# One layer of attention and NF4 FFN on one core: the second weight chunk of a step, two score groups and SP's reads in another order

## The chip, the cores and the metric

The kernel runs on one core of a Trainium2 chip. The metric is the device time of one execution in microseconds. An execution uses TensorE (PE), VectorE (DVE), ScalarE (ACT), GpSimd (POOL), and the queue of SyncE (SP), which issues nearly all DMAs. Each has its own instruction order, written out by hand, and they are held together by semaphores.

## The reference

```
x = x + attention(layernorm(x))     # 2 sequences x 1024 tokens x 512; 32 query heads, 8 key/value heads of 128
                                    # causal, window of 64 tokens; projections wq, wk, wv, wo in float32
x = x + ffn(layernorm(x))           # silu(x Wg) * (x Wu), then Wd; 1792 hidden
                                    # Wg, Wu, Wd: 4-bit codes, NF4_CODE[q] * absmax per block of 64
```

All of it is float32 in the reference.

## The kernel before

**Numbers.** Every large product is made of float32r matmuls with each operand split in two: hi is the rounded value, lo the rest. A product is three matmuls (hi hi, hi lo, lo hi). ScalarE mostly makes hi, VectorE or GpSimd makes lo by a subtraction. So tiles come in pairs: xnT_hi and xnT_lo, qkv_hi and qkv_lo (the weights of one key/value group), wo_hi and wo_lo, pT_hi and pT_lo (the transposed probabilities), oT_hi and oT_lo (the attention's output).

**Steps.** The attention is 32 steps (STEPS): 2 sequences x 8 key/value groups x 2 halves of 512 tokens. An even step is the first half of a group, an odd one the second. Steps 2 to 13 and 18 to 29 are in loops, two steps an iteration; steps 0, 1, 14 to 17, 30 and 31 are written out since they carry extra work: normalising and transposing the tokens of the second sequence (14, 15), their variances (0, 1 and, for the FFN, 16, 17), the FFN's first tiles (30, 31). Behind the attention come seven pairs of FFN tiles.

**TensorE in step c (L1264 to L1339).** Score groups 0 and 1 (each 8 matmuls of 128 columns); output tiles 1 and 2 of step c - 1; scores 2; output tile 3 of step c - 1; scores 3; then, for step c + 1, the projections of values, keys and four queries (12 matmuls of 512 columns each, with the weights' lo part in the last four, L1201), and between them the products of probabilities and values `values(0..3)` of step c, with `outputs(i, c, 0)` ahead of the last. A score group waits until VectorE has added the mask to the group two before it, since they share a PSUM bank (L1284); at steps 0, 15 and 16 the first two wait for all xnT tiles of the sequence (L1281).

**VectorE in step c (L881 to L986).** `softmax(j)` adds the mask and takes the row maximum; ScalarE makes the exponentials; `recip(j)` the reciprocal of the row sums; GpSimd's `normalise(j)` multiplies (L482); `turn(j)` transposes 32 x 32 blocks (L928); SP writes the result to DRAM and reads it back in transposed order (`turn_write`, `turn_read`), ScalarE rounds it (pT_hi), VectorE takes the rest (`pT(j)`, L837), and `values(j)` can run. `oT(j)` is the difference for the attention's output (L837), `residual(c, k)` adds an output tile to the residual (L994). `turn_v` does with the next step's values what `turn` does with the probabilities (j = 4 in SP's names).

**Chunks.** The FFN weights are decoded beside the attention, two chunks of 128 x 256 a step. GpSimd makes eight lines of a chunk (`nf_lines`: L459, L460, L466, L475), VectorE combines them in `nf_least` (4 operations, L843 to L846), `nf_halves` (2, L853, L854) and `nf_scaled` (2, L860, L864), SP stores the result (`nf_store`) and loads codes and scales.

**GpSimd in two steps (L504).** Even step: four normalises, the second lines of the step before, four pieces of wo_lo (L445), the lines of chunk 0. Odd step: normalise 0 and 1, four pieces of qkv_lo for the next group (L437), normalise 2 and 3, the lines of chunk 1, the last two pieces of qkv_lo, lines of the odd step's chunk 0. TensorE's projections for the next even step wait piece by piece for qkv_lo (L1199). In the last two steps there are no lines; `first_wf` splits the first four pieces of the FFN's weights at the end (L491, L495), and `wf_down` two more.

**SP in step c (L296 to L322)** issues in a fixed order and waits at each: writes and reads of `turned`, the chunk's store and loads, the next weights.

The special steps give VectorE extra work at named points (`point("query3")`, `point("out0")` and others, L1046, L1061).

Of the kernel before, what the change touches and what calls it, by code (L numbers as in the profile page):

```python
# [27 lines left out]
SEQ_TILES = SEQ // P  # L28
# [68 lines left out]
def build(nc, x, w_qkv, w_o, codes, absmax, out):  # L97
    ctx = ExitStack()
    with ctx:
# [108 lines left out]
        def _(sp):  # L208
# [87 lines left out]
            def step(i, c, load=None, ahead=True, nf=True, nf_before=True):  # L296
# [5 lines left out]
                turn_read(i, c, 0)  # L302
                turn_write(i, c, 2)
                turn_read(i, c, 1)
                turn_write(i, c, 3)
                turn_read(i, c, 2)
                if ahead:
                    turn_write(i, c, 4)
                    turn_read(i, c, 4)
                if nf_before:  # L310
                    nf_store(i, c, -2)
                turn_read(i, c, 3)
# [78 lines left out]
        def _(pool):  # L391
# [112 lines left out]
            def iteration(i, it, nf=True):  # L504


                c = 2 * it
# [5 lines left out]
                if nf:  # L513
                    nf_lines(i, c, 0)
                normalise(i, c + 1, 0)
                normalise(i, c + 1, 1)
                if nf:
                    split_qkv(i, it + 1, 0, 4)
                normalise(i, c + 1, 2)
                normalise(i, c + 1, 3)  # L520
                if nf:
                    nf_lines(i, c, 1)
                    split_qkv(i, it + 1, 4, 6)
                    nf_lines(i, c + 1, 0)
                else:
                    first_wf(0, 4)
# [266 lines left out]
        def _(dve):  # L793
# [87 lines left out]
            def step(i, c, nf=True, ahead=True, extra={}):  # L881
# [71 lines left out]
                recip(1)  # L953
                turn(1)
                if not first:
                    residual(i, c - 1, 2)
                softmax(2)
                if not first:
                    residual(i, c - 1, 3)
                softmax(3)  # L960
                recip(2)
# [4 lines left out]
                if ahead:  # L966
                    turn_v(i, c + 1)
                point("keys")
                pT(0)
# [6 lines left out]
                chunk(1, nf_least)  # L976
# [3 lines left out]
                chunk(1, nf_halves, nf_scaled)  # L980
                pT(3)
                oT(2)
                point("query3")
                residual(i, c, 0)
                oT(3)
# [60 lines left out]
            def four(f, n, t):  # L1046

                return {"start": [(n, t), (n, t + 1)] if t == SEQ_TILES else [],
                        "query0": [(f, t), (n, t + 2)], "query1": [(f, t + 1), (n, t + 3)],
                        "query2": [(f, t + 2)], "out0": [(f, t + 3)],  # L1050
                        "query3": [(n, t + 4), (n, t + 5)] if t == SEQ_TILES else []}
# [96 lines left out]
        def _(pe):  # L1148
# [115 lines left out]
            def step(i, c, ahead=True, extra={}):  # L1264
# [11 lines left out]
                def scores(j):  # L1276
                    if j == 0:
                        pe.wait_ge(sem("qk_copied"), times(i, c, 5, 5))
                    if j < 2 and i is None and c in tiles_before:

                        pe.wait_ge(sem("xnT_split"), tiles_before[c])  # L1281
# [29 lines left out]
                if not first:  # L1311
                    outputs(i, c - 1, 1)
                    outputs(i, c - 1, 2)
                scores(2)
                if not first:
                    outputs(i, c - 1, 3)
                scores(3)
# [164 lines left out]
```

## Time and profile before

| what | value |
|---|---|
| median of 3 runs | 1620.64 us (1619.95 to 1621.42) |
| the profiled execution | 1619.32 us |
| its span, first to last instruction | 1617.7 us |
| mean granted clock of TensorE, share of full | 0.993 |
| busy: PE, DVE, ACT, POOL | 1575.0, 1146.6, 660.3, 854.3 us |
| instructions | 26600 |
| attention steps, from the first scores at 30.3 us to the FFN's first product at 1151.8 us | 32 |

PE's busy time is matmuls that overlap each other in the pipeline, so it shows where TensorE had something in flight, not that it ran at its peak. Rows of the timeline give start, duration, engine, line, operation and tiles, and in brackets the idle time of the engine just before and what ended it. The second is the one to read for a bottleneck, the distances between starts for the pace.

### The profile page before, as it was taken

How to read it: one execution, taken by the hardware profiler on the slowest of the kernel's cores; microseconds unless marked ns; L12 is line 12 of the kernel's file. 1: busy time of each engine (PE TensorE's matmuls, PEld its weight loads, DVE VectorE, ACT ScalarE, POOL GpSimd, SP SyncE). 2: the span in 40 equal slices, each digit the busy share in tenths (PEclk: the TensorE clock that was granted, in tenths of full speed). 3: DMA queues.
4: the chain of work that ended last, by engine and by line, in shares of the span. 5: the costliest groups of instructions: out<-in, count | busy, mean ns of one | idle time of the engine just before them, and what ended most of it. 6: DMA issues, size and time to landing. Idle time of an engine off the chain costs nothing.

```text
span 1617.7 us, 26600 instructions
## 1 busy us (share of the span) xinstructions
PE 1575.0 (97%) x7806; PEld 1326.7 (82%) x7806; DVE 1146.6 (71%) x1994; ACT 660.3 (41%) x1815; POOL 854.3 (53%) x1232
## 2 busy tenths in 40 slices
PE   8999999999999999999999999997999999999999
PEld 7788888888888788888888888886778888888887
DVE  5688778777777778878777877778646685774333
ACT  3554555555554554545555455554411120110110
POOL 4557556575655646574565755655016475573200
PEclk9999999999999999999999999998899999999999
DMA  5444544444544444454444454444102031121002
GB/s 205 154 146 152 173 136 157 140 154 145 167 154 137 144 135 149 134 164 156 148 147 149 151 167 138 161 135 138 56 0 72 31 93 58 39 81 43 0 0 104
DMA packets 182162, 194.67 MB, mean 120 GB/s; under 512 B 20192, under 2 KB 147168, under 8 KB 178016
## 3 DMA queue, kind: packets, MB, share of 16 engines
q1 hardware_dynamic: 172896, 178.33, 33.6%
q10 hardware_dynamic: 9216, 15.73, 4.3%
q8 instruction: 23, 0.38, 0.1%
q14 instruction: 27, 0.22, 0.0%
HBM read 121.11 MB, written 57.15 MB: 110 GB/s over the span
## 4 chain that ended last, share of the span: by engine, by line
PE 54%; issue 17%; POOL 15%; DVE 5%; SPq 4%; DMA 3%; ACT 1%; POOLq 0%; ACTq 0%; DVEq 0%
PE ps_r L1155 19%; PE ps_o L1155 12%; PE ps_s L1155 9%; POOL probs L482 4%; PE ps_r L1201 4%; PE ps_r L1196 4%; PE ps_r L1197 4%; POOL qkv_lo L437 4%; POOL nf_line L466 4%; SPq L293 3%; PE ps_s L1289 3%; DMA turn_dram<-turned 2%; POOL wo_lo L445 2%; DVE turned L928 1%; POOL nf_line L459 1%
## 5 line engine op out<-in xcount | busy, mean ns | idle before, releaser
L482 POOL TENSOR_TENSOR probs<-probs,rsum 128x512 f32<-128x512 f32 x128 | 133.2, 1040 | 390.4 <-DVE rsum L915 390.4
L1196 PE MATMUL ps_r<-xnT_hi,qkv_hi 128*128 128x512 f32 x764 | 302.4, 396 | 0.0
L1197 PE MATMUL ps_r<-xnT_lo,qkv_hi 128*128 128x512 f32 x764 | 298.5, 391 | 0.0
L655 ACT ACTIVATE probs<-probs,negmax 128x128 f32<-128x128 f32 x512 | 199.5, 391 | 184.2 <-DVE negmax L907 184.1
L466 POOL TENSOR_SCALAR nf_line<-nf_line 128x256 f32<-128x256 f32 x420 | 218.6, 521 | 26.3
L1201 PE MATMUL ps_r<-xnT_hi,qkv_lo 128*128 128x512 f32 x764 | 206.2, 392 | 2.4 <-POOL qkv_lo L437 2.4
L1155 PE MATMUL ps_r<-wo_hi,oT_hi 128*128 128x512 f32 x512 | 205.6, 401 | 0.0
L1155 PE MATMUL ps_r<-wo_hi,oT_lo 128*128 128x512 f32 x512 | 200.0, 391 | 0.0
L1155 PE MATMUL ps_r<-wo_lo,oT_hi 128*128 128x512 f32 x512 | 199.7, 390 | 0.0
L928 DVE STREAM_TRANSPOSE turned<-probs 128x512 f32<-128x512 f32 x128 | 91.1, 712 | 138.4 <-POOL probs L482 138.4
L760 ACT ACTIVATE silu_g<-ps_s 128x512 f32<-128x512 f32 x56 | 33.5, 599 | 342.7 <-PE ps_s L1155 342.7
L1201 PEld LDWEIGHTS ps_r<-xnT_hi,qkv_lo 128*128 128x128 f32 x764 | 142.3, 188 | 35.5 <-POOL qkv_lo L437 6.5
L1196 PEld LDWEIGHTS ps_r<-xnT_hi,qkv_hi 128*128 128x128 f32 x764 | 144.4, 189 | 26.9
L1197 PEld LDWEIGHTS ps_r<-xnT_lo,qkv_hi 128*128 128x128 f32 x764 | 144.2, 189 | 26.5
L491 POOL TENSOR_SCALAR qkv_hi<-w_raw 128x512 fp32r<-128x512 f32 x42 | 29.5, 702 | 205.6 <-PE ps_r L1155 127.0
L1289 PEld LDWEIGHTS ps_s<-kT,qT 128*128 128x128 f32 x1024 | 126.6, 191 | 11.3 <-issue 4.9
L1289 PE MATMUL ps_s<-kT,qT 128*128 128x128 f32 x1024 | 130.0, 275 | 5.4 <-DVE xnT_lo L817 4.5
L600 ACT ACTIVATE qT<-ps_r 128x512 f32<-128x512 f32 x128 | 76.0, 594 | 125.6 <-PE ps_r L1201 125.4
L837 DVE TENSOR_TENSOR oT_lo<-ps_o,oT_hi 128x512 fp32r<-128x512 f32 x128 | 87.7, 685 | 55.0 <-ACT oT_hi L559 54.6
L437 POOL TENSOR_TENSOR qkv_lo<-w_raw,qkv_hi 128x512 fp32r<-128x512 f32 x96 | 124.3, 1322 | 1.7
L1098 DVE TENSOR_TENSOR resid<-ps_o,resid 128x512 f32<-128x512 f32 x112 | 77.4, 691 | 65.8 <-PE ps_o L1155 65.3
L559 ACT ACTIVATE oT_hi<-ps_o 128x512 fp32r<-128x512 f32 x128 | 76.5, 598 | 113.0 <-PE ps_o L1155 108.7
(103 smaller groups left out, 3588.1 us busy)
## 6 DMA issues: line engine op xcount, KB each, us to landing
turn_dram<-turned SPq DMA_DIRECT2D x160, 256.0 KB, 2.1
pT_lo<-turn_dram SPq DMA_DIRECT2D x512, 64.0 KB, 2.0
w_raw<-w_qkv_dram SPq DMA_DIRECT2D x15, 1536.0 KB, 6.6
w_raw<-w_o_dram SPq DMA_DIRECT2D x16, 1024.0 KB, 5.3
vshift<-vtile ACTq DMA_DIRECT2D x48, 256.0 KB, 3.5
nf_q<-codes_dram SPq DMA_DIRECT2D x84, 128.0 KB, 2.7
nf_am<-absmax_dram SPq DMA_DIRECT2D x168, 64.0 KB, 2.7
w_ffn_dram<-nf_line SPq DMA_DIRECT2D x84, 128.0 KB, 1.8
```

The costliest lines, as they stand in the source:

```text
L437: pool.tensor_tensor(qkv_lo[:, cols], w_raw[:, cols], qkv_hi[:, cols].bitcast(F32), ALU.subtract).then_inc(sem("qkv_split"), 1)
L466: last = pool.tensor_scalar(L[j], {0: q, 7: L[3], 8: L[7]}[shift], slope, intercept, ALU.mult, ALU.add)
L482: pool.tensor_tensor(p, p, rsum[:, j, :, None].broadcast_to([P, 4, P]), ALU.mult).then_inc(sem("normalised"), 1)
L655: last = act.activation(probs[:, j, t, :], probs[:, j, t, :], ACT.Exp, bias=negmax[:, j % 2, t:t + 1], accum_out=rowsum[:, j, t:t + 1])
L837: return dve.tensor_tensor(lo, ps, hi.bitcast(F32), ALU.subtract)
L928: dve.transpose(turned_out(j % 2), probs[:, j].rearrange("p t k -> p (t k)")).then_inc(sem("p_turned"), 1)
L1098: dve.tensor_tensor(r, ps_o[t % 2][:], r, ALU.add).then_inc(sem("down_added"), 1)
L1155: last = pe.matmul(ps, s, m, start=(a == 0), stop=(a == n - 1))
L1196: pe.matmul(ps, part(qkv_hi, k), xnT_hi[:, k, toks], start=(k == 0), stop=False)
L1197: pe.matmul(ps, part(qkv_hi, k), xnT_lo[:, k, toks], start=False, stop=False)
L1201: last = pe.matmul(ps, part(qkv_lo, k), xnT_hi[:, k, toks], start=False, stop=(k == KC - 1))
L1289: last = pe.matmul(ps_s[j % 2][:, at:at + P], qT[:, g, 2 * j + b].rearrange("p h q -> p (h q)"), kT[:, u, keys], start=True, stop=True)
```

## The change

Five orders are changed, and one wait. No instruction is added or left out.

- VectorE: the second chunk of a step (4 + 2 + 2 operations), which was spread around pT(2), oT(1) and pT(3), stands whole behind oT(2): `nf_least` and `nf_halves` ahead of `residual(i, c, 0)`, `nf_scaled` behind it. softmax(2) goes ahead of turn(1), softmax(3) ahead of recip(2) and residual 3. The last xnT_lo tile of steps 14 and 15 moves from "out0" to "query3", ahead of the chunk.
- TensorE: scores 2 stand between output tiles 1 and 2, scores 3 between 2 and 3. At steps 0, 15 and 16 scores 0 wait for one xnT tile fewer.
- SP: read 1 ahead of write 2; read 3 ahead of read 4 and the store.
- GpSimd, last two steps: three pieces of the FFN's weights ahead of step 31's first normalise, the fourth between its second and third.

```diff
@@ SP, step
                 turn_read(i, c, 0)
+                turn_read(i, c, 1)
                 turn_write(i, c, 2)
-                turn_read(i, c, 1)
                 turn_write(i, c, 3)
                 turn_read(i, c, 2)
                 if ahead:
                     turn_write(i, c, 4)
+                turn_read(i, c, 3)
+                if ahead:
                     turn_read(i, c, 4)
                 if nf_before:
                     nf_store(i, c, -2)
-                turn_read(i, c, 3)
@@ GpSimd, iteration
                 if nf:
                     nf_lines(i, c, 0)
+                else:
+                    first_wf(0, 3)
                 normalise(i, c + 1, 0)
                 normalise(i, c + 1, 1)
                 if nf:
                     split_qkv(i, it + 1, 0, 4)
+                else:
+                    first_wf(3, 4)
                 normalise(i, c + 1, 2)
                 normalise(i, c + 1, 3)
...
-                else:
-                    first_wf(0, 4)
@@ VectorE, step
                 recip(1)
+                softmax(2)
                 turn(1)
                 if not first:
                     residual(i, c - 1, 2)
-                softmax(2)
+                softmax(3)
+                recip(2)
                 if not first:
                     residual(i, c - 1, 3)
-                softmax(3)
-                recip(2)
                 turn(2)
...
+                pT(0)
                 point("keys")
-                pT(0)
...
                 point("query1")
-                chunk(1, nf_least)
                 pT(2)
                 oT(1)
                 point("query2")
-                chunk(1, nf_halves, nf_scaled)
                 pT(3)
                 oT(2)
                 point("query3")
+                chunk(1, nf_least, nf_halves)
                 residual(i, c, 0)
+                chunk(1, nf_scaled)
                 oT(3)
@@ VectorE, four
-                        "query2": [(f, t + 2)], "out0": [(f, t + 3)],
-                        "query3": [(n, t + 4), (n, t + 5)] if t == SEQ_TILES else []}
+                        "query2": [(f, t + 2)],
+                        "query3": [(f, t + 3)] + ([(n, t + 4), (n, t + 5)] if t == SEQ_TILES else [])}
@@ TensorE, step
-                        pe.wait_ge(sem("xnT_split"), tiles_before[c])
+                        pe.wait_ge(sem("xnT_split"), tiles_before[c] - 1 + j)
...
-                if not first:
-                    outputs(i, c - 1, 1)
-                    outputs(i, c - 1, 2)
-                scores(2)
-                if not first:
-                    outputs(i, c - 1, 3)
-                scores(3)
+                for k in range(1, 4):
+                    if not first:
+                        outputs(i, c - 1, k)
+                    if k < 3:
+                        scores(k + 1)
```

## Rows read from the trace of the kernel before

**Rows 1.** The page, busy us of each engine, its share of the span, instructions.
```profile
PE 1575.0 (97%) x7806; PEld 1326.7 (82%) x7806; DVE 1146.6 (71%) x1994; ACT 660.3 (41%) x1815; POOL 854.3 (53%) x1232
```
**Rows 2.** Waits, whole span: who for whom, us, times, longest.
```profile
PE ps_o L1155 <- DVE pT_lo L837: 18.4, 16, 3.5
...
PEld ps_r L1201 <- POOL qkv_lo L437: 6.5, 14, 2.3
...
PE ps_s L1289 <- DVE xnT_lo L817: 4.5, 2, 2.4
```
**Rows 3.** Windows of steps 17, 18, 22, 30, 31: length, busy, clock, DMA share.
```profile
621.30:658.80 37.50, 35.62 (x179) 30.20 (x178) 30.98 (x59) 17.93 (x53) 22.57 (x32) 0.95 0.52 166
658.80:694.50 35.70, 33.98 (x178) 28.85 (x177) 30.07 (x51) 19.34 (x53) 19.09 (x26) 1.00 0.41 123
...
797.20:832.10 34.90, 34.02 (x178) 28.77 (x177) 27.81 (x47) 18.07 (x51) 19.29 (x27) 1.00 0.48 152
...
1072.40:1106.90 34.50, 34.01 (x179) 28.89 (x178) 27.37 (x49) 16.91 (x50) 14.78 (x18) 1.00 0.48 146
1106.90:1151.80 44.90, 35.74 (x174) 30.08 (x173) 34.43 (x57) 19.70 (x53) 16.83 (x16) 0.81 0.37 115
```
**Rows 4.** TensorE's timeline, steps 22 and 23: start, duration, instruction, idle before.
```profile
797.18 1.95 PE L1289 MATMUL ps_s<-kT,qT 128*128 128x128 f32 x16
...
819.85 0.28 PE L1155 MATMUL ps_o<-pT_hi,vshift 128*128 128x256 f32 x1
...
827.76 0.39 PE L1155 MATMUL ps_o<-pT_hi,vshift 128*128 128x256 f32 x1 [0.88 <-DVE pT_lo L837]
...
832.13 1.95 PE L1289 MATMUL ps_s<-kT,qT 128*128 128x128 f32 x16
...
866.00 1.95 PE L1289 MATMUL ps_s<-kT,qT 128*128 128x128 f32 x16
```
**Rows 5.** VectorE's timeline, step 22 and the start of 23.
```profile
812.83 0.42 DVE L844 TENSOR_TENSOR nf_line<-nf_line 128x256 f32<-128x256 f32 x1
...
821.47 0.69 DVE L837 TENSOR_TENSOR oT_lo<-ps_o,oT_hi 128x512 fp32r<-128x512 f32 x1 [1.30 <-ACT oT_hi L559]
...
823.96 1.52 DVE L845 SCALAR_TENSOR_TENSOR nf_line<-nf_line 128x256 f32<-128x256 f32 x1
826.83 0.88 DVE L837 TENSOR_TENSOR pT_lo<-pT_lo,pT_hi 128x512 fp32r<-128x512 f32 x1
...
828.76 0.61 DVE L854 TENSOR_TENSOR nf_line<-nf_line 128x256 f32<-128x256 f32 x1
...
833.57 0.68 DVE L901 TENSOR_TENSOR probs<-ps_s,mask 128x512 f32<-128x512 f32 x1
```
**Rows 6.** GpSimd's timeline, steps 22 and 23.
```profile
821.04 5.59 POOL L445 TENSOR_TENSOR wo_lo<-w_raw,wo_hi 128x512 fp32r<-128x512 f32 x4
...
828.63 2.88 POOL L466 TENSOR_SCALAR nf_line<-nf_line 128x256 f32<-128x256 f32 x5
...
839.08 1.04 POOL L482 TENSOR_TENSOR probs<-probs,rsum 128x512 f32<-128x512 f32 x1 [0.97 <-DVE rsum L915]
...
845.69 1.04 POOL L482 TENSOR_TENSOR probs<-probs,rsum 128x512 f32<-128x512 f32 x1 [0.58 <-DVE rsum L915]
...
856.01 2.72 POOL L437 TENSOR_TENSOR qkv_lo<-w_raw,qkv_hi 128x512 fp32r<-128x512 f32 x2
```
**Rows 7.** Timeline of step 17: VectorE, GpSimd, TensorE.
```profile
625.38 0.69 DVE L901 TENSOR_TENSOR probs<-ps_s,mask 128x512 f32<-128x512 f32 x1
...
647.04 2.92 POOL L437 TENSOR_TENSOR qkv_lo<-w_raw,qkv_hi 128x512 fp32r<-128x512 f32 x2
...
648.59 1.39 PE L1201 MATMUL ps_r<-xnT_hi,qkv_lo 128*128 128x512 f32 x4 [1.88 <-POOL qkv_lo L437]
```
**Rows 8.** VectorE's timeline: a variance in step 16, two differences in step 31.
```profile
620.98 0.68 DVE L796 BATCH_NORM_STATS2 stats<-resid 128x6 f32<-128x512 f32 x1
...
1127.53 2.78 DVE L837 TENSOR_TENSOR pT_lo<-pT_lo,pT_hi 128x512 fp32r<-128x512 f32 x2
```

## The prediction

> **What bounds the kernel now.** I read the busy shares of the page first (TensorE is busy 97% of the span [rows 1], so only its idle time or its clock can give time back), then the waits by releaser, then the length of every attention step, from one first score matmul to the next, and last the instructions of one even and one odd step. In the waits the reader is to see that TensorE's named idle time is small and mostly of two kinds: values products waiting for VectorE's pT_lo, and projections waiting for GpSimd's qkv_lo (14 weight loads, 0.5 us each) [rows 2]. In the step lengths: an even step of the loops takes 34.95 us and an odd one 33.87 [rows 4], at a granted clock of 1.00 [rows 3], the level of 2.4 GHz, so an even one idles 1.1 us and an odd one not at all. TensorE's floor is 33.85 us a step.
>
> The 1.1 us of the even step: the third values product starts at 827.76 after a wait of 0.88 for pT_lo [rows 4]. VectorE had the previous output difference at 821.47, but then ran four operations of the weight chunk, one of them shown at 1.52 us, and reached pT_lo only at 826.83 [rows 5]. They are long because GpSimd splits w_o there (four of 1.4 us, up to 826.6 [rows 6]); the same operation takes 0.42 where GpSimd is idle [rows 5].
>
> The odd step has no idle time, but no slack either: GpSimd starts the fifth piece of qkv_lo at 856.01, 23.9 us after the step's first score (832.13) [rows 4, 6], is through with it 1.35 us later, and TensorE comes to it then (the 14 short waits of rows 2). What sets that start: the first softmax, 833.57; recip, and the second normalise at 839.08 (5.5 later); four pieces of qkv_lo, 5.0 (from 840.1, its end, to the idle time of rows 6); the third normalise at 845.69, after 0.58 of waiting for a recip; and from there a fixed row of turn, four chunk operations, recip, fourth normalise and eight lines, 10.3, to 856.01 [rows 6].
>
> **The chunk behind the third output difference.** In an even step pT_lo for the third product now follows at 822.1 and takes 0.9 (1.74 at most by any row of L837 beside the w_o split); TensorE wants it at 826.75. The wait goes. There are 10 ordinary even steps (4 to 12 and 20 to 28), which have this length within 0.05: 10 x 1.1 = 11.0 gained. Step 16 has the same wait: 1.1. Step 30, at 34.5 [rows 3], has 0.6.
>
> What is late instead is the first softmax of the next step. I follow VectorE through the end of the even step at 797.18. Without the wait the third product starts at 826.8, and the next step's scores at 831.05 (832.13 less 1.08). Its oT_lo comes 1.6 after a values product starts (819.85 to 821.47 [rows 4, 5]): 828.4, and is out of the way by 829.0. Then eight chunk operations, all beside GpSimd's lines for the next chunk (828.63 and on [rows 6]): they follow each other by 0.53 there (828.23 to 828.76), with 0.12 more where one waits for the one before, so six take 3.3, to 832.3; residual 0.6, to 832.9; the two scaled ones 0.95, to 833.9; the last oT_lo 0.6; softmax at 834.5. That is 3.4 us after the scores start, where it is 1.4 now. VectorE's busy time does not grow; its order now puts 5 us of chunk ahead of the softmax.
>
> TensorE's third score group needs that mask. Today it comes after two output tiles, now after one: 1.8 + 2.7 = 4.5 us after the step's start. The mask is done at 3.4 + 0.7 = 4.1. No wait in an ordinary step, with 0.4 to spare.
>
> GpSimd pays in the odd step. Softmax to the second normalise 5.5, one operation 1.0, four pieces 5.0 (moving softmax 2 ahead of turn 1 changes nothing of that), then 10.3: the fifth piece starts 21.7 to 21.9 after softmax, that is 3.4 + 21.7 = 25.1 after the step's start, against 23.9: 1.2 later, and TensorE had at most 0.1 of slack. I take 1.3 us per odd step. One step of the kernel before shows this very case: step 17, where four variance pairs delay softmax to 625.38, 4.0 after the scores; the fifth piece starts at 647.04, 1.8 later than usual, and TensorE waits 1.88 [rows 7]. So the mechanism is measured, only its dose is an estimate. The bounds: if the chunk went at the 0.33 pace it has where GpSimd is idle (0.42 operations [rows 5]), softmax would be 1.6 earlier and the wait nil; if softmax came as late as in step 17, it is 1.9. Twelve ordinary odd steps (3 to 13, 19 to 29): 12 x 1.3 = 15.6 lost, bounds 0 and 23.
>
> A rule bears on this. The eight moved operations read two SBUF tensors each, and beside GpSimd they take 0.6 next to its single-input lines and 1.5 next to its two-input split [rows 5, 6]. The Trainium skill, GPSIMD Engine Reference (Specifications), says that GpSimd's SBUF interfaces are shared with VectorE and contended by VectorE instructions that read two SBUF inputs. By that rule alone the new place is no better than the old, since GpSimd runs in both; at the old place's 1.43 a piece, softmax would come 7 us later still, and 12 odd steps would lose 84 more. The row of the new place has 0.53, and by it the sum stands.
>
> **Scores between output tiles, softmax 2 and 3 earlier.** The four score groups and their matmuls are the same, with as many changes between kinds: 0 on TensorE. On VectorE softmax 2 fills the 1.2 idle us ahead of turn 1, and residual 3 the idle time ahead of turn 2. In even steps, where nothing stands between the normalises, that brings the fourth normalise about 1 us forward, which covers the late softmax: w_o's split, ended 0.9 us before TensorE needs it, ends no later. In odd steps the four pieces of qkv_lo swallow it. Worth 0 of itself; without it even steps would pay too.
>
> **Reads regrouped on SP.** Four issues of a read take 1.75 us. Read 1 now goes ahead of write 2; both are due before turn 2 is done. Read 3 stands ahead of read 4 and of the store of the chunk, so pT 3 lands 2 to 3 us earlier, and the store goes out 2 us later, still ahead of GpSimd's use of its buffer by some tenths. The second store and scales wait for VectorE until 833.9; behind them stand only the next codes and a write due at 839. 0; if the store's cover went, some tenths on GpSimd, which then idles to 837.06 anyway.
>
> **Special steps.** Steps 14 to 16: TensorE waits 4.5 us in two waits, the longer 2.4, at the starts of 15 and 16 for the xnT split [rows 2] that now stands ahead of the chunk (and each score waits for its own tile only): 4.5 gained. But two xn and the split (1.6) make step 15's softmax 5.0 late, and its third score waits 1.2; 0.3 more for step 16: net 3.0. Steps 2, 17 and 18: the step before each holds two pairs of variances (each pair 1.6; 0.7 for one bn_stats [rows 8]) around the chunk, so softmax starts 3.4 + 3.2 = 6.6 late, its mask is done at 7.3 against 4.5: a wait of 2.8. Steps 2 and 18 last 35.7 now [rows 3] and 36.65 then: 1.8 lost. Step 17: 2.8, and 1.6 for qkv_lo, 38.3 without a fall of the clock against 37.5 with one: 0.8 lost, 2.5 with one, 1.7 taken. Step 31 lasts 44.9 at a mean clock of 0.81 [rows 3]: VectorE's operations go slowly beside GpSimd's six pieces for the FFN (two pT_lo 2.78 instead of 1.4 [rows 8]). Three of the pieces now run before the step's first normalise, where GpSimd idles 10 us, and one between two normalises: 2.6 gained, 0.6 lost by a later softmax: 2.0 gained, bounds 4 gained and 1 lost.
>
> **Sum.** -11.0 - 1.1 - 0.6 - 3.0 + 1.8 + 1.7 - 2.0 + 15.6 = +1.4. The profiled execution took 1619.32 (span 1617.7 and 1.6 around it), 1.3 below the median of 1620.64. So 1622.0 against the median. What the FFN does is unchanged, it starts as much later or earlier as step 31 ends.
>
> **Rivals.** (1) Faster: the wait for the fifth piece stays under 0.6, since the chunk runs at the 0.33 pace or the chain from softmax has slack that I don't see. For it: GpSimd's lines have gaps. Against: they cover 826.7 to 832.6 whole. Its price: 15.6 less, 7 to 16 us, 1605 to 1614. (2) Slower, by the clock: step 17's wait of 1.88 is followed by matmuls at half the clock (four projections 1.39 instead of 1.07; the step's mean 0.95 [rows 3, 7]), 1.7 us in all; the wait of 2.4 ahead of scores was not. If the new waits reach 1.9, each can cost that too: 12 x (0.6 + 1.7) = 28, to 1649; with a third of them 1628 and up. It decides from a softmax 4.0 late on. (3) The chunk at the 1.43 pace by the rule above: 84 more, 1705; no row in the new place has it. (4) The change doesn't do it: pT_lo still late, since its read or ScalarE is late; both were done by 821.5 now. Then 11 more: 1633.
>
> **Numbers.** Forecast, 1615 to 1628 (the wait between 0.8 and 1.8): 0.53. Rival 1: 0.27. Rival 2: 0.16. Rival 3: 0.01. Rival 4: 0.03. Range 1608 to 1631. A measurement of this kernel tells about 0.2%, 3.2 us, from no change. Faster by more: all of rival 1 and a sixth of the forecast, 0.36. Slower by more: rivals 2 to 4 and a fifth of the forecast, 0.31. The same: 0.33.
>
> **What would show it.** Even steps at 33.85 with no wait for pT_lo; softmax 0 about 3.4 us after the first score; a wait of TensorE at L1201 for qkv_lo, about 1.3, in each odd step, which then lasts about 35.2; steps 2 and 18 with a wait of 2.8 at a score. Wrong if odd steps stay at 33.9 (too little VectorE delay), if they show a lower clock, or if even steps wait at the third score.

## The result, and the profile after

| what | before | after |
|---|---|---|
| median, both on the same chip, 10 runs each | 1620.55 us (1619.95 to 1621.81) | 1615.51 us (1612.58 to 1618.06) |
| ratio | | 0.9968, 95% interval 0.9959 to 0.9978 |
| the profiled execution, its span | 1619.32, 1617.7 us | 1613.36, 1611.8 us |
| busy VectorE, GpSimd | 1146.6, 854.3 us | 1090.2, 842.9 us |
| attention: first scores to the FFN's first product | 30.3 to 1151.81 | 31.0 to 1145.85 |

The change made the kernel faster by 5.0 us, 0.32%, where 1.4 us slower was forecast. The traces differ by 5.96 us in the time at which the FFN starts, and the FFN is as long as before. The lines of the changed kernel are those of before plus 3 for TensorE, VectorE and ScalarE, plus 1 for GpSimd.

The page after, busy us of each engine (the row of before is [rows 1]):

```profile
PE 1569.0 (97%) x7806; PEld 1325.3 (82%) x7806; DVE 1090.2 (68%) x1994; ACT 658.4 (41%) x1815; POOL 842.9 (52%) x1232
```

VectorE issues the same instructions and is busy 56 us less: its two-input operations lie less beside w_o's split. The chunk's new place isn't the whole of that, since the changed kernel with the chunk in its old places (x_no_chunk below) is busy 1102.1 us on VectorE, 44.5 less than before. TensorE is still busy 97% of the span, so 56 us of VectorE bought at most its waits. Those are in the next view, the waits of after (who for whom: us, times, longest), against [rows 2]:

```profile
PEld ps_r L1204 <- POOL qkv_lo L438: 20.7, 15, 2.0
PE ps_r L1204 <- POOL qkv_lo L438: 14.7, 14, 1.6
...
PE ps_s L1292 <- DVE probs L904: 6.4, 6, 1.9
...
PE ps_o L1158 <- DVE pT_lo L840: 4.1, 1, 4.1
```

The wait for pT_lo was 18.4 us in 16 places and is 4.1 in one, at step 0. In its place stand 14.7 us for qkv_lo in 14 places, where it was 2.4 in two. One wait was traded for another of nearly its size.

Windows of the changed kernel: steps 17, 18, 22, 23 and 31 (length, busy of PE, PEld, DVE, ACT, POOL, granted clock, DMA share and GB/s), against [rows 3]:

```profile
619.10:656.80 37.70, 34.23 (x178) 28.74 (x177) 27.18 (x56) 17.85 (x53) 22.28 (x32) 1.00 0.48 153
656.80:692.40 35.60, 33.95 (x178) 28.86 (x177) 28.25 (x54) 19.67 (x53) 17.30 (x25) 1.00 0.41 123
796.20:829.90 33.70, 33.70 (x179) 28.95 (x177) 24.43 (x46) 17.96 (x51) 18.59 (x28) 1.00 0.44 136
829.90:864.60 34.70, 34.02 (x178) 28.87 (x177) 25.14 (x48) 17.73 (x53) 22.80 (x32) 1.00 0.50 168
...
1104.20:1145.80 41.60, 32.45 (x174) 27.64 (x173) 34.49 (x62) 19.38 (x53) 16.50 (x16) 0.88 0.40 119
```

Step 22 lasts 33.70 with TensorE busy for 33.70, and no ordinary step of any kernel below is shorter: I call this the floor. Step 17 is at the full clock throughout, where it was at 0.95.

The length of each step, from one first score matmul to the next, summed over groups of steps:

| steps | before | after | difference | forecast |
|---|---|---|---|---|
| even, 4 to 12 and 20 to 28 (10) | 34.95 each | 33.70 each | -12.5 | -11.0 |
| odd, 3 to 13 and 19 to 29 (12) | 33.85 each | six of 34.7, six of 35.4 | +14.5 | +15.6 |
| 14 to 16 | 111.5 | 105.9 | -5.7 | -4.1 |
| 2, 17, 18 | 108.9 | 109.2 | +0.25 | +3.5 |
| 30 and 31 | 79.4 | 75.3 | -4.1 | -2.6 |
| 0, 1 and what is ahead of them | 96.2 | 97.8 | +1.6 | 0 |
| sum | | | -5.96 | +1.4 |

TensorE's timeline in an odd step of either length, 11 and 23, against [rows 4]: the first scores, and the projections that wait (in brackets the idle time before).

```profile
435.45 1.20 PE L1204 MATMUL ps_r<-xnT_hi,qkv_lo 128*128 128x512 f32 x4 [1.40 <-POOL qkv_lo L438]
...
829.90 1.95 PE L1292 MATMUL ps_s<-kT,qT 128*128 128x128 f32 x16
...
855.94 1.21 PE L1204 MATMUL ps_r<-xnT_hi,qkv_lo 128*128 128x512 f32 x4 [0.68 <-POOL qkv_lo L438]
```

Step 11 starts at 408.69. VectorE's timeline around the ends of steps 10 and 22, and beside qkv_lo's last pieces in 11 and 23, against [rows 5]:

```profile
406.69 0.63 DVE L846 SCALAR_TENSOR_TENSOR nf_line<-nf_line 128x256 f32<-128x256 f32 x1
...
411.96 0.68 DVE L904 TENSOR_TENSOR probs<-ps_s,mask 128x512 f32<-128x512 f32 x1
...
433.51 0.77 DVE L840 TENSOR_TENSOR pT_lo<-pT_lo,pT_hi 128x512 fp32r<-128x512 f32 x1
...
827.89 0.41 DVE L846 SCALAR_TENSOR_TENSOR nf_line<-nf_line 128x256 f32<-128x256 f32 x1
...
832.78 0.68 DVE L904 TENSOR_TENSOR probs<-ps_s,mask 128x512 f32<-128x512 f32 x1
...
854.72 1.72 DVE L840 TENSOR_TENSOR pT_lo<-pT_lo,pT_hi 128x512 fp32r<-128x512 f32 x1
```

GpSimd's, at the same places, against [rows 6]:

```profile
404.62 0.41 POOL L460 TENSOR_SCALAR nf_line<-nf_q 128x256 f32<-128x256 int32 x1 [1.53 <-issue]
...
433.83 2.82 POOL L438 TENSOR_TENSOR qkv_lo<-w_raw,qkv_hi 128x512 fp32r<-128x512 f32 x2
...
818.82 5.48 POOL L446 TENSOR_TENSOR wo_lo<-w_raw,wo_hi 128x512 fp32r<-128x512 f32 x4
...
825.90 0.41 POOL L460 TENSOR_SCALAR nf_line<-nf_q 128x256 f32<-128x256 int32 x1 [1.60 <-issue]
...
854.62 2.96 POOL L438 TENSOR_TENSOR qkv_lo<-w_raw,qkv_hi 128x512 fp32r<-128x512 f32 x2
```

The reader is to see two things. First, the forecast's chain for odd steps is there: softmax 0 comes 2.88 us (step 23) or 3.27 (step 11) after the first scores, where it was 1.4 [rows 4, 5]; the fifth piece of qkv_lo starts 24.72 or 25.14 us into the step, where it was 23.9; TensorE waits 0.68 or 1.40. Second, something that the forecast valued at nothing: the split of w_o starts at 818.82, 22.6 us into the even step, where it was 821.04 - 797.18 = 23.9 [rows 4, 6].

### The profile page after: what moved, and what is told of

The parts are those of the page before. It is cut to its first block, busy times and chain, and to the rows that moved or that the text cites. A ratio compares the mean times of both kernels' runs of the same rounds, so it can differ in the third digit from the quotient of the medians.

```text
span 1611.8 us, 26601 instructions
## 1 busy us (share of the span) xinstructions
PE 1569.0 (97%) x7806; PEld 1325.3 (82%) x7806; DVE 1090.2 (68%) x1994; ACT 658.4 (41%) x1815; POOL 842.9 (52%) x1232
## 4 chain that ended last, share of the span: by engine, by line
PE 90%; DVE 4%; POOL 2%; SPq 1%; issue 1%; ACT 1%; DMA 0%; ACTq 0%; DVEq 0%
PE ps_r L1158 29%; PE ps_o L1158 15%; PE ps_r L1204 11%; PE ps_r L1199 10%; PE ps_r L1200 10%; PE ps_s L1158 9%; PE ps_s L1292 6%; POOL qkv_lo L438 2%; SPq L293 1%; PE ps_s L1169 1%; DVE stats L799 1%; DVE probs L904 0%; DVE xn L814 0%; DVE oT_lo L840 0%; POOL probs L483 0%
## 5 line engine op out<-in xcount | busy, mean ns | idle before, releaser
L467 POOL TENSOR_SCALAR nf_line<-nf_line 128x256 f32<-128x256 f32 x420 | 210.1, 500 | 26.3
L1204 PE MATMUL ps_r<-xnT_hi,qkv_lo 128*128 128x512 f32 x764 | 206.4, 392 | 14.7 <-POOL qkv_lo L438 14.7
L1204 PEld LDWEIGHTS ps_r<-xnT_hi,qkv_lo 128*128 128x128 f32 x764 | 142.5, 188 | 49.9 <-POOL qkv_lo L438 20.7
```

The costliest lines, as they stand in the source:

```text
L467: last = pool.tensor_scalar(L[j], {0: q, 7: L[3], 8: L[7]}[shift], slope, intercept, ALU.mult, ALU.add)
L1204: last = pe.matmul(ps, part(qkv_lo, k), xnT_hi[:, k, toks], start=False, stop=(k == KC - 1))
```

## The experiments

Each median is set against runs of the kernel before on the same chip: 1620.55 us for the changed kernel; 1621.06 for x_lines_late, x_no_chunk, x_chunk_alone and x_wf_old; 1620.71 for x_scores_only, x_reads_only, x_chunk_odd and x_chunk_even; 1622.59 for the three whose names begin with y. "Loop steps" are the ordinary ones, 3 to 13 and 19 to 29.

| kernel | median, us | ratio, interval | even loop steps | odd loop steps |
|---|---|---|---|---|
| after | 1615.5 | 0.9968 (0.9959 to 0.9978) | 33.70 | 34.7 or 35.4 |
| after, lines behind the last pieces | 1600.1 | 0.9882 (0.9866 to 0.9899) | 33.70 | 33.70 |
| after, chunk in its old places | 1588.5 | 0.9806 (0.9789 to 0.9822) | 33.70 | 33.70 |
| before, chunk moved alone | 1648.2 | 1.0172 (1.0155 to 1.0190) | 33.70 | 35.6 to 38.5 |
| after, FFN pieces in their old place | 1617.9 | 0.9987 (0.9978 to 0.9997) | 33.70 | 34.7 or 35.4 to 35.5 |
| before, both score orders alone | 1596.2 | 0.9844 (0.9827 to 0.9860) | 33.70 | 33.70 |
| before, reads alone | 1618.5 | 0.9984 (0.9974 to 0.9993) | 34.66 to 34.99 | 33.83 to 33.90 |
| after, chunk moved in odd steps only | 1598.0 | 0.9860 (0.9843 to 0.9876) | 33.70 to 34.02 | 33.70 |
| after, chunk moved in even steps only | 1610.4 | 0.9933 (0.9916 to 0.9950) | 33.70 | 34.66 to 35.40 |
| before, TensorE's score order alone | 1636.7 | 1.0082 (1.0059 to 1.0105) | 35.58 | 34.51 |
| before, VectorE's softmax order alone | 1619.7 | 0.9977 (0.9968 to 0.9987) | 34.99 | 33.90 |
| after, chunk and reads in their old places | 1586.9 | 0.9778 (0.9762 to 0.9795) | 33.70 | 33.70 |

### Is the odd step's wait GpSimd's order? (x_lines_late)

My theory of the result: the chunk's move pays in even steps and loses it again in odd ones, through the chain softmax, normalises, lines, fifth piece. If so, putting the last two pieces ahead of the chunk's lines takes the wait away, whatever VectorE does.

```diff
                     split_qkv(i, it + 1, 4, 6)
                     nf_lines(i, c, 1)
-                    split_qkv(i, it + 1, 4, 6)
```

> The changed kernel, with one order of GpSimd changed in odd steps: the last two pieces of qkv_lo stand ahead of the lines of chunk 1 instead of behind them (the lines take 5.8 us). Theory (the odd steps' loss is the chain softmax 0, second normalise, four pieces, third and fourth normalise, lines, fifth piece): the fifth piece starts about 19 us after the step's first score instead of 24.7 to 25.2, TensorE's 14 waits at L1204 (14.7 us) go, every odd loop step takes 33.7, and the time falls by 14 to 19 us to about 1598. The softmax stays as late as it is. Rival (the late softmax costs TensorE elsewhere too, or VectorE's chunk then waits for the lines and delays the next softmax): odd steps at 34.5 or more, 1608 or more.

Measured 1600.1 (1596.89 to 1601.95). GpSimd's and TensorE's timeline of this kernel, in an odd step that starts 818.6 us into the span:

```profile
836.77 1.04 POOL L483 TENSOR_TENSOR probs<-probs,rsum 128x512 f32<-128x512 f32 x1 [2.31 <-DVE rsum L918]
837.76 2.53 POOL L438 TENSOR_TENSOR qkv_lo<-w_raw,qkv_hi 128x512 fp32r<-128x512 f32 x2
...
840.39 1.07 PE L1204 MATMUL ps_r<-xnT_hi,qkv_lo 128*128 128x512 f32 x4
...
843.83 1.07 PE L1204 MATMUL ps_r<-xnT_hi,qkv_lo 128*128 128x512 f32 x4
```

The pieces follow the fourth normalise at once, 19.2 us into the step; no row of L1204 has idle time ahead of it, and all loop steps last 33.70. The softmax is as late as in the changed kernel (2.87 to 3.28 in odd steps). So the cause of the odd wait is as the forecast had it, and a late softmax costs nothing when the pieces don't stand at the end of GpSimd's chain. Nor do the later lines cost anything there. What is left of the move's price in this kernel, against the 1588.5 below, lies in the steps with extra work (the traces differ by 8.1 us at the FFN's start): step 2 37.8 against 34.0, 18 36.2 against 34.1, 14 and 15 2.0 more, 17 1.1 more.

### Is the chunk's move what brings the gain? (x_no_chunk, x_chunk_alone)

The first is the changed kernel with the chunk in its old places, the second the kernel before with only the chunk moved.

```diff
+                chunk(1, nf_least)
                 pT(2)
                 oT(1)
                 point("query2")
+                chunk(1, nf_halves, nf_scaled)
...
-                chunk(1, nf_least, nf_halves)
                 residual(i, c, 0)
-                chunk(1, nf_scaled)
```

> The changed kernel, with VectorE's second chunk back in its old places (four operations ahead of pT 2, four ahead of pT 3); scores, softmax order, reads, the xnT tile and the FFN's pieces stay changed. Theory (the chunk's move alone trades about 1.1 us in each even step for 1.0 to 1.7 in each odd one, so it is worth about nothing, and the gain of the change comes from the other edits): even loop steps near 34.9 with a wait for pT_lo, odd ones at 33.7 to 33.9, steps 14 to 16 and 31 as short as in the changed kernel; 1610 to 1616. Rival (the chunk's move brings the gain): 1620 or more.

> The kernel before with only VectorE's second chunk moved behind the third output difference. Theory: the wait for pT_lo in even steps goes, odd steps get a wait for qkv_lo of 0.7 to 1.6, and without the other orders more is late: GpSimd's split of w_o ends later, so that even steps wait up to 0.5 for it, and the xnT tile at steps 15 and 16 stands behind the chunk, 3 to 4 us later each. 1624 to 1634, slower than before. Rival (the move is good by itself): 1616 or less.

Both missed. Without the move the changed kernel is at 1588.5 (1587.93 to 1589.12): 27 us faster, not slower. I had expected the even wait for pT_lo to come back, and neither my theory nor its rival had a case in which it stays away. The second was expected at 1624 to 1634 and came out 14 us above that. Windows of an even and an odd step of this kernel, and of step 31, and the two rows that its waits have for the tiles in question:

```profile
708.90:742.60 33.70, 33.70 (x178) 28.96 (x177) 25.36 (x47) 17.97 (x51) 19.15 (x28) 1.00 0.48 150
742.60:776.30 33.70, 33.70 (x178) 28.95 (x177) 24.94 (x47) 17.73 (x53) 21.50 (x32) 1.00 0.51 161
1079.60:1121.30 41.70, 32.23 (x175) 27.62 (x174) 30.39 (x56) 19.37 (x53) 16.24 (x16) 0.88 0.39 118
```

```profile
PE ps_o L1158 <- DVE pT_lo L840: 2.9, 1, 2.9
...
PE ps_r L1204 <- POOL qkv_lo L438: 1.3, 2, 0.7
```

The one wait for pT_lo left is step 0's. Alone on the kernel before, the move takes the even wait away as forecast (33.70), and costs 27.1 us net: odd steps last 35.6 to 38.5, since the fifth piece starts 25.3 to 26.6 us into the step and TensorE waits 1.6 to 2.4. (The wait for w_o's split that I expected in even steps came only in 2 and 18, with 1.15.) The move thus costs 27 us on either base: 1648.2 - 1621.1, and 1615.5 - 1588.5. What gives the whole change its 5 us must be another part.

### Which part gives? (x_scores_only, x_reads_only, x_wf_old)

```diff
@@ x_scores_only, on before: TensorE and VectorE's new orders, nothing else
                 recip(1)
+                softmax(2)
                 turn(1)
                 if not first:
                     residual(i, c - 1, 2)
-                softmax(2)
+                softmax(3)
+                recip(2)
...
+                for k in range(1, 4):
+                    if not first:
+                        outputs(i, c - 1, k)
+                    if k < 3:
+                        scores(k + 1)
...
@@ x_reads_only, on before: SP's new order
@@ x_wf_old, on after: first_wf(0, 4) at the end of the iteration again
```

> The kernel before with two orders changed: TensorE's scores 2 and 3 between output tiles, and VectorE's softmax 2 and 3 and recip 2 one place earlier. Chunk, reads, xnT tile and FFN pieces as before. The kernel with everything but the chunk's move took 1588.5. Theory (these two orders alone free GpSimd about 1.8 us earlier in every step, so that the split of w_o is half over when VectorE's four chunk operations come, pT_lo is in time and the even steps' wait goes without the chunk's move): even loop steps 33.7 with no wait for pT_lo, odd ones 33.7; steps 14 and 15 as long as before; 1596 to 1602. Rival (the reads' regrouping frees the even step): even steps still 34.9, 1612 or more.

> The kernel before with SP's reads regrouped alone. Theory: no wait of TensorE ends on a read; read 3 lands earlier, the chunk's store goes out 2 us later, and even steps keep their wait for pT_lo; 1619 to 1622, the same. Rival: the even steps' wait for pT_lo goes or halves, 1615 or less.

> The changed kernel with GpSimd's first four pieces of the FFN's weights back behind step 31's normalises. Theory: step 31 takes 3 us more (44.9 instead of 41.6), since VectorE's two-input operations at its end run beside the split again; nothing else moves; 1618 to 1619. Rival (step 31's gain comes from the order of scores or reads): within 1 us of the changed kernel.

Both score orders alone: 1596.2 (1594.72 to 1598.18), 24.5 us faster, as the theory formed after x_no_chunk had it. x_no_chunk starts the FFN another 9.4 us earlier: 6.4 of them in steps 14 and 15 (38.0 and 39.6 here, 35.6 and 35.6 there), where the xnT order and its waits act, 1.8 in step 31 (43.4 and 41.65), where the FFN's pieces do, and 1.3 in steps 17 and 18. (In step 31 one order more differs, which the diff of the change has and its list leaves out: pT(0) stands ahead of the extra work at "keys". It wasn't run alone; x_wf_old has it, and its step 31 lasts 44.4 against 44.9 before.) The reads are worth 2.2 us on the kernel before, about what a measurement tells from nothing, though six of the ten even loop steps are 0.3 shorter in the trace; 1618.5 is just under the 1619 to 1622 expected. The FFN's pieces in their new place are worth 2.4 by the medians (1617.9 to 1615.5, also near that limit), 2.8 by step 31 of the traces (44.4 against 41.6); the forecast had 2.0.

The mechanism, read in an even step. TensorE's rows for scores 2 and 3 of x_scores_only, in step 22, which starts at 783.98; then VectorE's softmax 3 and the pT_lo that used to be late; then GpSimd's fourth normalise and w_o's split:

```profile
783.98 1.95 PE L1289 MATMUL ps_s<-kT,qT 128*128 128x128 f32 x16
788.51 1.05 PE L1289 MATMUL ps_s<-kT,qT 128*128 128x128 f32 x8
792.14 1.05 PE L1289 MATMUL ps_s<-kT,qT 128*128 128x128 f32 x8
...
793.38 0.68 DVE L901 TENSOR_TENSOR probs<-ps_s,mask 128x512 f32<-128x512 f32 x1
...
808.27 0.69 DVE L837 TENSOR_TENSOR oT_lo<-ps_o,oT_hi 128x512 fp32r<-128x512 f32 x1 [2.21 <-ACT oT_hi L559]
808.88 1.11 DVE L843 SCALAR_TENSOR_TENSOR nf_line<-nf_line 128x256 f32<-128x256 f32 x1
809.91 1.51 DVE L844 TENSOR_TENSOR nf_line<-nf_line 128x256 f32<-128x256 f32 x1
811.35 0.61 DVE L845 SCALAR_TENSOR_TENSOR nf_line<-nf_line 128x256 f32<-128x256 f32 x1
811.89 0.62 DVE L846 TENSOR_TENSOR nf_line<-nf_line 128x256 f32<-128x256 f32 x1
812.42 0.68 DVE L837 TENSOR_TENSOR pT_lo<-pT_lo,pT_hi 128x512 fp32r<-128x512 f32 x1
...
798.75 1.04 POOL L482 TENSOR_TENSOR probs<-probs,rsum 128x512 f32<-128x512 f32 x1 [2.77 <-DVE rsum L915]
...
805.87 5.28 POOL L445 TENSOR_TENSOR wo_lo<-w_raw,wo_hi 128x512 fp32r<-128x512 f32 x4
```

The same places in the kernel before, whose step 22 starts at 797.18: scores 3, residual 3, softmax 3, the fourth normalise, and the second of the four chunk operations beside the split.

```profile
808.06 1.05 PE L1289 MATMUL ps_s<-kT,qT 128*128 128x128 f32 x8
...
808.26 0.69 DVE L994 TENSOR_TENSOR resid<-ps_r,resid 128x512 f32<-128x512 f32 x1 [0.28 <-PE ps_r L1155]
809.15 0.69 DVE L901 TENSOR_TENSOR probs<-ps_s,mask 128x512 f32<-128x512 f32 x1 [0.20 <-PE ps_s L1289]
...
814.08 1.04 POOL L482 TENSOR_TENSOR probs<-probs,rsum 128x512 f32<-128x512 f32 x1 [2.31 <-DVE rsum L915]
...
822.54 1.50 DVE L844 TENSOR_TENSOR nf_line<-nf_line 128x256 f32<-128x256 f32 x1
```

Counted from the start of step 22 in each: scores 3 at 8.2 against 10.9, softmax 3 at 9.4 against 12.0, the fourth normalise at 14.8 against 16.9, w_o's split at 21.9 against 23.9. VectorE's first output difference, ahead of `nf_least`, comes at 24.3 in both. Before, the whole of `nf_least` lay beside the split, three of its four operations took 1.5, and pT_lo started 29.65 into the step [rows 4, 5]; now the split is over at 27.2, only two of the four are slow (1.11 and 1.51), and pT_lo starts at 28.4. TensorE wants it at 29.6. So 2 us earlier on GpSimd, by way of the softmax, is enough to remove the wait that the chunk's move was credited with.

Where the 24.5 us lie: the two traces differ by 21.1 at the FFN's start, and 17.0 of that stands in steps that waited for pT_lo (12.5 in the ten even loop steps, 2.5 in 2 and 18, 1.2 in 16, 0.8 in 30). The odd loop steps give 1.8, step 17 another 1.8, step 31 1.5; steps 14 and 15 are 1.1 longer.

The pair also shows why the floor is 33.70 and not 33.85: the odd step of before held a wait of some 0.15 us for the fifth piece (the many short waits of [rows 2]; the four matmuls of L1201 that need it are followed by the next row after 1.03 us there, after 0.90 here). Here that piece starts at 23.25 instead of 23.9, and there is none.

### Which of the two orders? (y_pe_only, y_softmax_only)

> The kernel before with TensorE's new order of scores 2 and 3 alone; VectorE keeps softmax 2 behind residual 2 and softmax 3 behind residual 3. Theory: the gain of the two orders together (1596 against 1620.7) comes through the fourth normalise of the even step; residual 3 still waits for the third output tile, which ends when it ended before, so softmax 3 and the fourth normalise come no earlier, w_o's split starts some 23.9 us after the step's start, and the even wait for pT_lo of 0.9 stays: 1616 to 1622. Rival: the earlier scores are enough, the even wait goes and the step falls to 33.70: 1596 to 1603.

> The kernel before with VectorE's new order alone (softmax 2 ahead of turn 1, softmax 3 and recip 2 ahead of residual 3); TensorE keeps its old order. Theory: scores 3 are TensorE's last group before the projections, so softmax 3 comes at best one residual (0.6 us) earlier, and turn 1 has to wait for scores 2: the w_o split starts under 0.7 us earlier, the even wait shrinks to 0.3 to 0.9, 1612 to 1621. Rival: VectorE's order is the cause, whole: 1596 to 1603. Worse than 1625 if turn 1 behind softmax 2 makes the first transposed tile late.

TensorE's order alone: 1636.7 (1632.75 to 1638.82), 14 us slower, outside both ranges. VectorE's alone: 1619.7 (1615.63 to 1620.55), 2.9 us faster, within the 1612 to 1621 expected. That is hardly more than nothing, and it lies in no loop step: they last 34.99 and 33.90 against 34.95 and 33.85 before. The trace, of the slowest of its ten runs, has the FFN start 1.3 us later than before. Both: 24.5 us faster. The rows of y_pe_only, in the even step that starts at 808.31: residual 3, softmax 3, w_o's split, and TensorE's wait.

```profile
820.30 0.69 DVE L994 TENSOR_TENSOR resid<-ps_r,resid 128x512 f32<-128x512 f32 x1 [1.19 <-PE ps_r L1155]
820.90 0.68 DVE L901 TENSOR_TENSOR probs<-ps_s,mask 128x512 f32<-128x512 f32 x1
...
832.82 5.57 POOL L445 TENSOR_TENSOR wo_lo<-w_raw,wo_hi 128x512 fp32r<-128x512 f32 x4
...
839.52 0.39 PE L1155 MATMUL ps_o<-pT_hi,vshift 128*128 128x256 f32 x1 [1.50 <-DVE pT_lo L837]
```

Scores 3 come 2.7 us earlier, but VectorE's softmax 3 stands behind residual 3, and that waits for the third output tile, which now follows the scores and ends 0.9 us later (residual 3 at 12.0 into the step against 11.1). Softmax 3 comes at 12.6 instead of 12.0, w_o's split at 24.5 instead of 23.9, and the wait for pT_lo grows from 0.9 to 1.5. My expectation had "no earlier" and missed "later": an order is not neutral because the thing waited for is the last in both. The same 0.6 us makes odd steps wait 0.47 for qkv_lo.

With VectorE's order alone softmax 3 is first in the queue but waits for scores that are TensorE's last group as ever: 12.0 into the step, as before.

```profile
810.20 0.69 DVE L901 TENSOR_TENSOR probs<-ps_s,mask 128x512 f32<-128x512 f32 x1 [1.02 <-PE ps_s L1289]
...
822.12 5.59 POOL L445 TENSOR_TENSOR wo_lo<-w_raw,wo_hi 128x512 fp32r<-128x512 f32 x4
```

(The split starts at 822.12 - 798.23 = 23.9.) So neither order alone is the cause; the pair is. The producer's place and the consumer's place have to move together.

### Where does the chunk's move cost? (x_chunk_odd, x_chunk_even)

The changed kernel with the chunk moved in one kind of step, at its old places in the other. A chunk moved in an even step delays the softmax of the odd step after it, and the other way round. The edit shown is x_chunk_odd's; x_chunk_even has u == 0 in its place.

```diff
+                if not (u == 1):
+                    chunk(1, nf_least)
                 pT(2)
                 oT(1)
                 point("query2")
+                if not (u == 1):
+                    chunk(1, nf_halves, nf_scaled)
...
-                chunk(1, nf_least, nf_halves)
+                if u == 1:
+                    chunk(1, nf_least, nf_halves)
                 residual(i, c, 0)
-                chunk(1, nf_scaled)
+                if u == 1:
+                    chunk(1, nf_scaled)
```

> The changed kernel with VectorE's second chunk moved in odd steps only, in even ones in its old places. Theory (a late softmax costs only where GpSimd's chain to the fifth piece follows, in odd steps, and there softmax is late only if the even step before it held the chunk back): even steps start with a softmax 2.6 to 3.2 late and cost nothing, odd ones have no wait for qkv_lo, all loop steps 33.7; steps 2 and 18 wait about 1.8 for a mask; 1590 to 1594. Rival (a late softmax costs wherever it stands): 1600 or more.

> The changed kernel with VectorE's second chunk moved in even steps only. Theory: softmax of odd steps comes 2.9 or 3.3 late, the fifth piece starts at 24.7 or 25.1 instead of 23.3, odd loop steps take 34.7 or 35.4, and nearly the whole cost of the move is here: 1604 to 1613. Rival (the cost is split between both kinds of step): 1600 or less.

Moved in even steps only: 1610.4, within its range; the odd steps have the waits of after (0.67 to 1.37), the even ones are at the floor. Moved in odd steps only: 1598.0, above the 1590 to 1594 expected. The span is 8.0 us over that of x_no_chunk: 2.0 in the even loop steps (33.84 to 34.02 in nine of them, where I expected 33.70), 4.7 in steps 2 and 18 (36.4 against 34.05), and 1.2 in step 17. In steps 2 and 18 the variances already delay the softmax, and the chunk comes on top: TensorE waits 1.7 at the third scores. Against 1588.5 the two halves cost 22 and 9.5, together 31; the whole move costs 27. So they overlap a little, and most of it is the odd step's qkv_lo.

### Are the reads needed? (y_no_chunk_old_reads)

> The kernel after with the second chunk back in its old places and SP's reads back in their old order too. The same with the new reads took 1588.5. Theory: in a step without the wait for pT_lo the reads' order has no wait left to shorten, so 1587 to 1591. Rival: the 2 us that the reads alone gave on the kernel before come from steps that still wait (14 to 17, 31), or the earlier third read is what keeps pT_lo on time: 1591 to 1600.

Measured 1586.9 (1585.91 to 1588.62), where the theory had 1587 to 1591, and of all kernels run the lowest median, with x_no_chunk within the intervals (0.9778, 0.9762 to 0.9795, against 0.9806, 0.9789 to 0.9822). The new order of reads is worth 2 us while pT_lo is late, and nothing that can be told once it isn't. What would be kept of the change is thus the two score orders together, the earlier xnT tile with its waits, and the FFN's pieces.

## Why the prediction was wrong

It said 1622.0, 1.4 us slower; 1615.5 was measured. The step that failed is "Scores between output tiles, softmax 2 and 3 earlier ... Worth 0 of itself". It saw that "in even steps ... that brings the fourth normalise about 1 us forward", and booked this only as cover for a late softmax ("without it even steps would pay too", but without it they last 33.70 in x_chunk_alone). On the kernel before it is 2.1 us, and the pair of orders is worth 24.5. The other half of the miss is the chunk's move: the terms that the sum has for it come to 6.4 lost (-11.0 - 1.1 - 0.6 + 15.6 + 1.8 + 1.7), and it costs 27. That the total is off by only 6.5 us is luck, since these two errors of 20 and more have opposite signs. Three readings went wrong.

- The even wait has two ways out. The prediction saw that the four chunk operations "are long because GpSimd splits w_o there": L844 takes 0.42 at 812.83 [rows 5] and 1.50 at 822.54, beside the split. But it priced only the way out by VectorE's order, and not the one by having the split begin earlier.
- 33.85 was called TensorE's floor, "an odd one not at all" idle. A wait of 0.15 at L1201 stood in it. The floor is 33.70 (x_scores_only), 0.15 x 12 = 1.8 us that the odd steps could still give.
- Each part was judged in its place in the whole change, none by itself on the kernel before. The parts are no sum of such prices: the score orders give 24.5 alone, the chunk's move takes 27 on either base, and the gain of 11 that the prediction credited to the move was to be had without it.

Step by step:

- **Even steps**: no wait for pT_lo, right; 33.70 instead of 33.85, -12.5 instead of -11.0. Right in effect. The chunk's move does remove the wait alone (x_chunk_alone), but so do the score orders, and in the changed kernel both do.
- **Softmax 3.4 us after the scores**: 2.88 or 3.27. The mechanism is right; the chunk's operations run in part at the 0.33 pace, since GpSimd's lines start 1.4 to 1.5 us ahead of the output difference and end before the chunk does.
- **Fifth piece at 25.1, wait 1.3**: 24.72 and 25.14, waits of 0.68 and 1.40, mean 1.04; odd steps +14.5 instead of +15.6. x_lines_late shows the chain. That the number is close is in part luck: on the kernel before, the move alone makes waits of 1.6 to 2.4 (x_chunk_alone), and the rest of the change, with the score orders priced at nothing, takes the difference back. In even steps w_o's split starts 22.3 to 22.6 us into the step in the changed kernel, 23.9 to 24.2 in x_chunk_alone, so GpSimd's lines are further on when the chunk comes and the next softmax is 2.9 to 3.3 late instead of 3.4 to 4.8. That it is the score orders which do this, and not the reads, was not run.
- **Steps 2, 17 and 18**: mis-sized most. +3.5 forecast, +0.25 measured. Softmax comes at 5.6 to 5.8 instead of 6.6, the wait at the third scores is 1.65 to 1.87 instead of 2.8, and the clock did not fall in step 17, for which the sum held 0.9 us.
- **Steps 14 to 16**: -5.7 instead of -4.1 (step 15's third score waits 0.36 instead of 1.2). **Step 31**: -3.3 instead of -2.0, with its mean clock at 0.88 instead of 0.81. **Start and steps 0 and 1**: 1.6 us longer, where the prediction had no term.
- **Reads at 0**: 2.2 alone, 0 with pT_lo on time; fair.
- **Rivals.** The time fell in the forecast's own range (1615 to 1628), at its fast end, and the sign on the other side. Rival 1, a wait under 0.6, did not happen. Rival 2, the clock, did not happen in the changed kernel, but did in x_chunk_alone (below). Rival 3, the chunk at 1.43 a piece, did not: in the new place GpSimd runs its single-input lines. Missing was the rival that mattered: that another part of the change removes the same wait.

Still open: what makes step 0 and what is ahead of it longer by 1.6 us. No run took that alone, and single executions differ there by as much: step 1 starts at 61.67 in the kernel before and at 60.03 in x_chunk_alone, which has the same orders up to there. Nor was the earlier xnT tile run by itself; that it gives the 6.4 us of steps 14 and 15 is read from the difference of two kernels which differ in the FFN's pieces and the reads too.

## What to carry to other kernels

When an engine's operations are late because another engine slows them, price both ways out: moving them, and making the other engine's work come earlier; look upstream for what sets its start. A producer's order and its consumer's order are one edit: here TensorE's alone loses 14 us, VectorE's alone gives 3 at most, and the pair gives 24.5. And ask of every part of a change what it gives with the rest left out, above all where two parts touch the same wait, since the one that looks like the remedy can be the one that costs.

## What the runs showed of the hardware

**Who starts first decides.** In step 23 of the changed kernel the fifth piece of qkv_lo starts at 854.62, VectorE's pT_lo at 854.72: VectorE's operation takes 1.72 instead of 0.68, and TensorE goes on 1.32 us after the piece began. In step 11 pT_lo starts at 433.51, the piece at 433.83: pT_lo takes 0.77, and TensorE goes on 1.62 after the piece began. Two two-input operations overlap in both; the one that started second bears more of it. The twelve odd loop steps of the changed kernel are of these two kinds, six and six: TensorE goes on 1.32 to 1.34 us after the piece began where the piece was first by 0.1, 1.62 to 1.63 where pT_lo was first by 0.3. So a piece that starts 0.42 us later (25.14 against 24.72 into the step) makes the wait 0.72 longer. Why some steps are of one kind and some of the other shows one level up: GpSimd's lines start 1.99 us ahead of the chunk's first operation in step 22 and 2.07 ahead in step 10, and that operation takes 0.41 or 0.63. Differences of 0.1 us thus become 0.7 us on TensorE, and which steps are of which kind changes: x_wf_old has the same orders in these steps, and in its trace nine of the twelve are of the long kind, 2.2 us more in all. That would fit the wider spread of the changed kernel's runs (5.5 us against 1.9); that link is argued, not shown. The Trainium skill, GPSIMD Engine Reference (Specifications), says that GpSimd's SBUF interfaces are shared with VectorE and contended by VectorE instructions with two SBUF inputs. These rows agree: 1.72 us for an operation that takes 0.68 elsewhere.

**The clock after a wait.** In x_chunk_alone a wait of 1.65 us for qkv_lo is followed by matmuls at full speed, one of 1.87 by matmuls at half the clock, the 1.2 GHz level (0.41 instead of 0.28 each; the granted clock is 0.50 from 304 to 306 us), and its step lasts 37.45 instead of 35.6:

```profile
232.91 1.21 PE L1201 MATMUL ps_r<-xnT_hi,qkv_lo 128*128 128x512 f32 x4 [1.65 <-POOL qkv_lo L437]
233.96 0.28 PE L1155 MATMUL ps_o<-pT_hi,vshift 128*128 128x256 f32 x1
...
302.50 1.38 PE L1201 MATMUL ps_r<-xnT_hi,qkv_lo 128*128 128x512 f32 x4 [1.87 <-POOL qkv_lo L437]
303.69 0.41 PE L1155 MATMUL ps_o<-pT_hi,vshift 128*128 128x256 f32 x1
```

But a wait of 1.92 in step 25 of the same kernel left the step at 35.95 (no fall), and the wait of 1.87 at the third scores in step 17 of the changed kernel did not lower it either. The length of one wait does not decide alone. In this kernel such a wait is a risk of about 1.7 us: five of the twelve odd steps of x_chunk_alone (3, 7, 11, 19, 27) last 37.4 to 38.5 for it. That is some 8.5 of the 14 us by which that kernel came out above the top of its expected range; steps 1, 15 and 17 (37.8, 40.2 and 40.45, against 34.5, 37.9 and 37.5 before) have the most of the rest.
